# One stage for the first cross attention of a Perceiver stack: another order of products, maxima, buffers and blocks

## The chip, the cores and the metric

One core of a Trainium2 chip runs the whole program. Times are device microseconds of one execution; the median of the runs shown is 1796.43 us. The profiled execution is another one and has its own time.

## The reference, cut to what matters

The program computes two layers of a Perceiver (512 latent tokens of width 512, context of 8192 rows of width 512). Only the first step of the first layer is touched: cross attention of 16 heads of width 32.

```python
x = x + _L0_xattn_ref(_layernorm(x), ctx, ctx, W_q, W_k, W_v, W_o)   # the step that is changed
x = x + _L0_attn_ref(_layernorm(x), ...)                             # a dynamic convolution follows
...
def _L0_xattn_ref(query, key, value, W_q, W_k, W_v, W_o):
    q, k, v = proj(query, W_q), proj(key, W_k), proj(value, W_v)     # (x @ W.T), split into 16 heads of 32
    p = softmax(einsum('bhqd,bhkd->bhqk', q, k) / sqrt(32))
    return einsum('bhqk,bhkd->bhqd', p, v) @ W_o.T
```

## The kernel before, in words

Products of fp32 numbers are made of rounded halves: each operand is cut into a high part (ACT, a cast) and a low part (the difference, DVE or POOL), and `split_product` (line 41) adds three products for each tile of 128 rows. A projection of one 128x512 tile is 12 matmuls; half of one is 6, called a half product here.

`context_maxima` runs over 16 chunks of 512 context rows. For each chunk TensorE makes four key tiles and then four value tiles, each as two half products, into PSUM banks 6 and 7 by turns. ACT copies a finished key tile (line 330, the high part) or value tile (341), DVE takes a key tile's low part (386), POOL cuts the next chunk's context (355, 357) and makes the differences of the two halves of a key tile's columns (360). SP stores keys and values to DRAM and loads the next chunk's context (lines 301 to 308).

In the same loop the row maxima of the scores are found, by pairs of heads. For each of 32 pairs of a chunk TensorE makes two score products, one against the second half of the chunk and one against the differences (line 403), in a slot of two banks; three slots serve all pairs in turn. ACT keeps the excess of the first half over the second (318), DVE adds it to the second half and takes the maximum (371). TensorE may use a slot again when DVE has read the pair three before. After each half product, two pairs are issued: in a chunk's value tiles those of its first two head groups, in the next chunk's key tiles those of its last two. A chunk's pairs begin with its value tiles, and the last chunk's second half of pairs (16) follows the last product alone.

`context_mixing` begins when all maxima are read and all keys and values are stored. DVE reduces the maxima over the chunks (532, 541), TensorE transposes them (576), DVE negates and cuts them (544 to 548), and SP copies them as two further rows into the stack of queries (504); TensorE's first score product waits for all eight of these DMAs. Then 64 units (4 head groups by 16 chunks) run: scores (587), exponentials on ACT (526), mixing with the values (606), sums of the exponentials on DVE (557, 560) and TensorE (593). Four buffers of keys and values are filled by SP (493, 497).

A block of the program ends there, and all engines meet. In the next block `finish_cross` loads W_o and x again, inverts the sums (691), spreads them to the heads (710), multiplies, cuts, and makes the output projection and the sum into x (702). The same block prepares the convolution's weights (`convolution_zeros`, `convolution_weights`): memsets on DVE (818 to 820), small loads by SP (838 to 860), gates on ACT (882, 883) and DVE (889 to 901). `dynamic_convolution` begins with the normalisation of x (113), which stands behind the gates in DVE's program.

Each engine runs its instructions in the order in which the program lists them; waits are on semaphores. All loads and stores are issued by SP on one queue.

Of the kernel before, what the change touches and what calls it, by code (L numbers as in the profile page):

```python
# [134 lines left out]
QUADS = HEADS // HPG * KT  # L135
PAIRS = 2 * QUADS
# [6 lines left out]
BATCH = 2  # L143

def maxima_of(c):

    before = [(c - 1, g, t) for g in (2, 3) for t in range(KT)] if c > 0 else []
    own = [(c, g, t) for g in (0, 1) for t in range(KT)] if c < CHUNKS else []  # L150
    return before, own

def quad_number(c, g, t):
    return QUADS * c + KT * g + t

class Queries:

    def __init__(self, nc, s):
        self.qs = s.sb("qs", [P, HEADS // HPG, HPG, TOK], F32R)
        self.mxc = s.sb("mxc", [P, KT, HEADS, CHUNKS], F32)
        self.keys = nc.dram_tensor("ctx_keys", (2, HEADS // HPG, P, CTX), F32).ap()
        self.values = nc.dram_tensor("ctx_values", (HEADS // HPG, CHUNKS, P, KT * P), F32).ap()
        self.bank = s.stack.enter_context(nc.psum_tensor(f"{s.tag}_bank", [P, 8, 512], F32))

def context_maxima(nc, I, keep, block):
# [4 lines left out]
    ident, ident_made, Q = keep["ident"], keep["ident_made"], keep["queries"]  # L174
    qs, mxc, bank = Q.qs, Q.mxc, Q.bank
    with ExitStack() as stack:
        s = Scope(nc, stack, "cm", keep["stages"])
        wk = [s.sb(f"wk{i}", [P, KT, D], F32R) for i in range(2)]
        wv = [s.sb(f"wv{i}", [P, KT, D], F32R) for i in range(2)]
        q_hi = s.sb("q_hi", [P, KT, TOK], F32R)  # L180
        ctx_raw = s.sb("ctx_raw", [P, 2, HALF_TILES, CHUNK], F32)
        ctx, k_cut, v = [None, None], [None, None], [None, None]

        def room(i):
            ctx[i] = [s.sb(f"ctx{i}{p}", [P, KT, CHUNK], F32R) for p in range(2)]
            k_cut[i] = [s.sb(f"k_cut{i}{p}", [P, KT, CHUNK + (1 - p) * HALF], F32R) for p in range(2)]
            v[i] = s.sb(f"v{i}", [P, KT, KT, P], F32)

        room(0)
        x_in, wq_in, wk_in, wv_in = s.sem("x_in"), s.sem("wq_in"), s.sem("wk_in"), s.sem("wv_in")  # L190
        ctx_in, cut_hi, cut_lo = [s.sem(f"ctx_in{i}") for i in range(2)], s.sem("cut_hi"), s.sem("cut_lo")
        normed_n, rooted, turned = s.sem("normed_n"), s.sem("rooted"), s.sem("turned")
        wq_hi, wq_lo, wk_hi, wk_lo, wv_hi, wv_lo = (s.sem(f"w{n}_{p}") for n in "qkv" for p in ("hi", "lo"))
        xt_hi, xt_lo, q_full, q_hi_n, q_lo_n, stacked = (s.sem("xt_hi"), s.sem("xt_lo"), s.sem("q_full"), s.sem("q_hi_n"),
                                                         s.sem("q_lo_n"), s.sem("stacked"))
        k_full, k_hi_n, k_lo_n, v_full, v_n = s.sem("k_full"), s.sem("k_hi_n"), s.sem("k_lo_n"), s.sem("v_full"), s.sem("v_n")
        k_stored, v_stored = [s.sem(f"k_stored{i}") for i in range(2)], [s.sem(f"v_stored{i}") for i in range(2)]
        k_diff, max_full, max_cut, max_read = s.sem("k_diff"), s.sem("max_full"), s.sem("max_cut"), s.sem("max_read")
        Q.stored = [(stacked, 16 * 3 * HPG)] + [(n[i], count * CHUNKS // 2) for i in range(2) for n, count in ((k_stored, 32), (v_stored, 16))]
        Q.max_read = max_read  # L200

        with ExitStack() as early:
            p = Scope(nc, early, "prep", keep["stages"])
            x = p.sb("x", [P, KT, D], F32)
            raw = [p.sb(f"raw{i}", [P, KT, D], F32) for i in range(2)]
            wq = [p.sb(f"wq{i}", [P, KT, D], F32R) for i in range(2)]
            stats = p.sb("st", [P, KT, 6], F32), p.sb("mv", [P, KT, 2], F32), p.sb("root", [P, 3, KT], F32)
            xt = [p.sb(f"xt{i}", [P, KT, TOK], F32R) for i in range(2)]
            q_lo = p.sb("q_lo", [P, KT, TOK], F32R)

            @block.sync
            def _(sp):
                sp.dma_start(x[:], rows(I["x"])).then_inc(x_in, 16)
                sp.dma_start(raw[0][:], rows(I["L0_xattn_W_q"])).then_inc(wq_in, 16)
                sp.dma_start(raw[1][:], rows(I["L0_xattn_W_k"])).then_inc(wk_in, 16)
                for piece in range(2):
                    sp.dma_start(ctx_raw[:, piece], rows(I["ctxT"])[:, HALF_TILES * piece:HALF_TILES * (piece + 1), 0:CHUNK]).then_inc(ctx_in[piece], 16)
                sp.wait_ge(wq_lo, KT)
                sp.dma_start(raw[0][:], rows(I["L0_xattn_W_v"])).then_inc(wv_in, 16)
                sp.wait_ge(q_lo_n, KT)  # L220
                for j in range(HPG):
# [4 lines left out]
            def _(act):  # L226
# [3 lines left out]
                for k in range(KT):  # L230
                    nc.scalar.copy(wq[0][:, k, :], raw[0][:, k, :]).then_inc(wq_hi, 1)
# [1938 lines left out]
```

## Time and profile before

| | |
|---|---|
| runs shown | 1796.43 us median of 3 (1792.94 to 1796.8) |
| the profiled execution | 1795.42 us, of which the profile's span is 1793.6 us |
| busy in the span | PE 1559.8 us (87%), DVE 1358.5 (76%), ACT 1134.1 (63%), POOL 320.4 (18%) |
| first cross attention | from the start to about 1163 us |
| dynamic convolution and all that follows | from 1166 us |

Busy time of PE (TensorE) counts matmuls whose ends are modelled, so a busy engine is not an engine at its peak. Times in the trace are from the span's start.
### The profile page before, as it was taken

To read this page: it belongs to the slowest core of one execution; us is meant where nothing else is said; L and a number is where in the kernel's file an instruction comes from.
4 is the path that set the end of the run, shared out by engine and by line. 5 is a ranking of instruction groups with operands and counts; after the bars stand their busy time and mean duration, and the time that the engine had idled before them with its cause. 6 is when DMAs were issued, how large, how long until landed. Compare 5 with 4: busy or idle time off the path is not lost. (4 is left out here: it accounts for less than half of the span.)

```text
span 1793.6 us, 23821 instructions
## 1 busy us (share of the span) xinstructions
PE 1559.8 (87%) x8181; PEld 896.0 (50%) x8184; DVE 1358.5 (76%) x3171; ACT 1134.1 (63%) x2150; POOL 320.4 (18%) x299
## 2 busy tenths in 40 slices
PE   6799999999998899999999999676534669789797
PEld 5466666666664344444444444353311545553676
DVE  3477777777778699999999999769678475487542
ACT  3466666666666799999999999362280325466331
POOL 3332422323321000000000000253042510320000
PEclk9899999999998799999999999888756768889998
DMA  5433334334331755554555543510200640360320
GB/s 162 143 142 127 114 137 141 132 107 138 141 118 72 166 135 121 128 128 124 130 123 125 133 119 77 176 75 1 95 0 0 163 109 2 92 156 1 117 94 24
DMA packets 103596, 192.27 MB, mean 107 GB/s; under 512 B 9012, under 2 KB 13140, under 8 KB 102964
## 3 DMA queue, kind: packets, MB, share of 16 engines
q1 hardware_dynamic: 103476, 190.75, 37.0%
q8 instruction: 66, 1.08, 0.3%
q14 instruction: 54, 0.44, 0.1%
HBM read 123.38 MB, written 51.42 MB: 97 GB/s over the span
## 5 line engine op out<-in xcount | busy, mean ns | idle before, releaser
L526 ACT ACTIVATE mix_probs<-l0x_bank 128x512 f32<-128x512 f32 x1024 | 509.1, 626 | 26.3 <-PE l0x_bank L587 26.3
L371 DVE CUSTOM_DVE_ANT_0 cm_above<-l0x_bank,cm_above 128x256 f32<-128x256 f32 x1024 | 372.9, 421 | 127.3 <-ACT cm_above L318 126.9
L560 DVE TENSOR_TENSOR mix_psums<-mix_psums,mix_probs 128x2048 f32<-128x2048 f32 x192 | 440.1, 2292 | 20.8 <-ACT mix_probs L526 1.1
L318 ACT ACTIVATE cm_above<-l0x_bank 128x512 f32<-128x512 f32 x512 | 280.1, 601 | 126.5 <-PE l0x_bank L403 126.0
L587 PE MATMUL l0x_bank<-l0x_qs,mix_ks 98*128 98x512 f32 x1024 | 282.4, 418 | 8.8 <-DMA l0x_qs<-mix_nm 8.6
L587 PEld LDWEIGHTS l0x_bank<-l0x_qs,mix_ks 98*128 98x128 f32 x1024 | 183.9, 189 | 173.8 <-ACT mix_probs L526 82.8
L606 PE MATMUL l0x_bank<-mix_probs,mix_v 128*32 128x512 f32 x2048 | 246.8, 600 | 0.0
L41 PE MATMUL l0x_bank<-cm_wv,cm_ctx 128*128 128x512 f32 x768 | 214.3, 414 | 0.0
L41 PE MATMUL l0x_bank<-cm_ctx,cm_wk 128*128 128x512 f32 x768 | 210.7, 411 | 1.4 <-DVE prep_q_lo L272 1.4
L41 PEld LDWEIGHTS l0x_bank<-cm_wv,cm_ctx 128*128 128x128 f32 x768 | 135.4, 189 | 54.9 <-issue 31.4
L41 PEld LDWEIGHTS l0x_bank<-cm_ctx,cm_wk 128*128 128x128 f32 x768 | 134.7, 188 | 55.1 <-issue 31.3
L403 PE MATMUL l0x_bank<-cm_k_cut,cm_q_hi 32*128 32x512 f32 x1024 | 139.8, 504 | 14.4 <-POOL cm_k_cut L360 12.5
L606 PEld LDWEIGHTS l0x_bank<-mix_probs,mix_v 128*32 128x32 f32 x2048 | 56.8, 109 | 120.2 <-issue 101.5
L403 PEld LDWEIGHTS l0x_bank<-cm_k_cut,cm_q_hi 32*128 32x128 f32 x1024 | 54.7, 184 | 111.0 <-issue 87.3
L686 POOL TENSOR_TENSOR l0o_w<-l0o_raw,l0o_w 128x512 fp32r<-128x512 f32 x4 | 5.0, 1271 | 558.6 <-ACT l0o_w L676 558.6
L355 POOL CAST cm_ctx<-cm_ctx_raw 128x512 fp32r<-128x512 f32 x60 | 36.9, 615 | 320.4 <-DMA cm_ctx_raw<-ctxT 320.4
L371 DVE DVE_READ_ACCUMULATOR2_ANT l0x_mxc<- 128x1 f32 x1024 | 85.1, 83 | 0.0
L557 DVE TENSOR_TENSOR mix_psums<-mix_probs 128x2048 f32<-128x2048 f32 x32 | 73.2, 2287 | 13.5 <-ACT mix_probs L526 13.2
L357 POOL TENSOR_TENSOR cm_ctx<-cm_ctx_raw,cm_ctx 128x512 fp32r<-128x512 f32 x60 | 77.4, 1291 | 4.8
L330 ACT CAST cm_k_cut<-l0x_bank 128x512 fp32r<-128x512 f32 x64 | 37.6, 587 | 39.8 <-PE l0x_bank L41 39.8
L341 ACT COPY cm_v<-l0x_bank 128x512 f32<-128x512 f32 x64 | 37.6, 587 | 35.0 <-PE l0x_bank L41 35.0
L360 POOL TENSOR_TENSOR cm_k_cut<-cm_k_cut 128x256 fp32r<-128x256 f32 x64 | 47.4, 741 | 29.6 <-ACT cm_k_cut L330 29.6
(350 smaller groups left out, 1856.1 us busy)
## 6 DMA issues: line engine op xcount, KB each, us to landing
mix_ks<-ctx_keys SPq DMA_DIRECT2D x192, 256.0 KB, 4.2
ctx_keys<-cm_k_cut SPq DMA_DIRECT2D x32, 1024.0 KB, 4.3
cm_ctx_raw<-ctxT SPq DMA_DIRECT2D x32, 512.0 KB, 6.5
ctx_values<-cm_v SPq DMA_DIRECT2D x16, 1024.0 KB, 5.3
mix_v<-ctx_values SPq DMA_DIRECT2D x64, 256.0 KB, 2.6
w_raw<-L_ffn_w SPq DMA_DIRECT2D x2, 4096.0 KB, 14.3
gu_raw<-L_ffn_w_gate SPq DMA_DIRECT2D x3, 1024.0 KB, 5.3
gu_raw<-L_ffn_w_up SPq DMA_DIRECT2D x3, 1024.0 KB, 5.3
```

The lines of the kernel that those rows point to most:

```text
L41: ins = pe.matmul(out, w(k), x(k), start=start and n == 0, stop=stop and n == 3 * steps - 1)
L318: nc.scalar.activation(above[n % MX_SLOTS][:], bank[:, b:b + 2, HALF:], ACT.Relu).then_inc(max_cut, 1)
L330: nc.scalar.copy(k_cut[c % 2][0][:, m, 0:CHUNK], bank[:, 6 + m % 2, :]).then_inc(k_hi_n, 1)
L357: nc.gpsimd.tensor_tensor(b[1][:, k, :], raw_k, f32(b[0][:, k, :]), ALU.subtract).then_inc(cut_lo, 1)
L360: nc.gpsimd.tensor_tensor(k_cut[c % 2][0][:, k, CHUNK:], keys[:, 0:HALF], keys[:, HALF:], ALU.subtract).then_inc(k_diff, 1)
L371: nc.vector.tensor_tensor_reduce(out=rest, in0=bank[:, b + j, 0:HALF], in1=rest, scale=1.0, scalar=-FAR, op0=ALU.add, op1=ALU.max, accum_o ...
L403: ins = nc.tensor.matmul(bank[:, b + j % 2, :], q_hi[part, g, P * t:P * t + P], k_cut[c % 2][0][part, g, HALF:], start=True, stop=True)
L526: nc.scalar.activation(probs[n % NPROBS][:, j, t, :], bank[:, i % RING, :], ACT.Exp, scale=SCALE).then_inc(ring_read, 1)
L557: nc.vector.tensor_tensor(total[:], p[:, :, 0, :], p[:, :, 1, :], ALU.add).then_inc(tile_added, 2)
L560: nc.vector.tensor_tensor(total[:], total[:], p[:, :, t, :], ALU.add).then_inc(tile_added, 1)
L587: nc.tensor.matmul(bank[:, i % RING, :], ks[n % NKV][0:KROWS, j, t * P:(t + 1) * P], qs[0:KROWS, n // CHUNKS, j, :], start=True, stop=True ...
L606: ins = nc.tensor.matmul(bank[DH * j:DH * j + DH, pv, :], v[n % NKV][:, t, DH * j:DH * j + DH], probs[n % NPROBS][:, j, t, :], start=(c == ...
```

## The change

`context_maxima`, `context_mixing` and `finish_cross` become one function, `context_attention`, in one block.

- The loop is written in 32 turns of eight half products, 256 steps. Turn 0 makes the keys of chunk 0, turn 1 the keys of chunk 1, then values and keys take turns, so that the keys of chunks 1 to 14 come three turns before their values; the last turn makes the values of chunk 15. Cut context has three buffers, not two.
- The pairs begin after step 8 and are dealt out at 40 to 19 steps, so that two or three pairs follow a step; the last follows step 251. In key turns DVE takes a key tile's low part ahead of the pairs of its step. After step 254 TensorE waits for the reduced maxima and transposes them; one half product follows.
- At the start W_v and the context of chunk 1 are loaded ahead of the stack of queries, POOL cuts chunk 1 ahead of W_v's low part, and TensorE makes the first key product without a wait for the queries' low part. ACT and DVE wait for the stack of queries at the first key tile of chunk 1.
- Buffers of the mixing lie over those of the loop in the order in which these come free. SP loads keys of units 0 and 1, then values of unit 0, then the maximum's rows; a score waits only for its own group's rows.
- W_o and x are loaded before unit 4, and W_o is cut by ACT before unit 6 and by POOL. The reciprocal reads the sums in PSUM; the output projection and the sum into x stand at the end of the mixing's block.
- The convolution's zeros are set by POOL, one after the other; its weights are prepared in the next block, which no longer has the output projection.

```diff
+def product_of(turn):
+    if turn == 0:
+        return "k", 0
+    if turn == TURNS - 1:
+        return "v", CHUNKS - 1
+    return ("k", (turn + 1) // 2) if turn % 2 == 1 else ("v", (turn - 2) // 2)
+
+def pairs_after(step):
+    begun = lambda s: min(PAIRS * CHUNKS, max(0, s + 1 - FIRST_PAIRS) * 40 // 19)
+    return range(begun(step - 1), begun(step))
...
 # SP, at the start
+                    sp.dma_start(wv_raw, rows(I["L0_xattn_W_v"])).then_inc(wv_in, 16)
+                    for piece in range(2):
+                        sp.wait_ge(cut_lo, HALF_TILES * (piece + 1))
+                        sp.dma_start(ctx_raw[:, piece], rows(I["ctxT"])[:, HALF_TILES * piece:HALF_TILES * (piece + 1),
+                                                                       CHUNK:2 * CHUNK]).then_inc(ctx_in[piece], 16)
+                    sp.wait_ge(q_lo_n, KT)
...
 # SP, in the loop
+                for c in range(CHUNKS):
+                    if 1 <= c < CHUNKS - 1:
...
+                    for cv in ((c - 1,) if c < CHUNKS - 1 else (c - 1, c)):
+                        if cv >= 0:
+                            sp.wait_ge(v_n, KT * (cv + 1))
+                            sp.dma_start(values_kept.rearrange("g c p n -> c p g n")[cv],
+                                         v[cv % 2][:].rearrange("p g t d -> p g (t d)")).then_inc(v_stored[cv % 2], 16)
 # ACT, in the loop
+                for step in range(STEPS):
+                    (kind, c), m = product_of(step // HALVES), step % HALVES // 2
+                    if step % 2 == 1 and kind == "k":
+                        act.wait_ge(k_full, KT * c + m + 1)
+                        if c == 1 and m == 0:
+                            after(act, prepared)
...
+                        nc.scalar.copy(k_cut[c % 2][0][:, m, 0:CHUNK], bank[:, 6 + m % 2, :]).then_inc(k_hi_n, 1)
...
+                    for n in pairs_after(step):
                         b = 2 * (n % MX_SLOTS)
                         act.wait_ge(max_full, n + 1)
                         nc.scalar.activation(above[n % MX_SLOTS][:], bank[:, b:b + 2, HALF:], ACT.Relu).then_inc(max_cut, 1)
 # POOL
+                for k in range(KT):
+                    cut(1, k)
+                for k in range(KT):
+                    pool.wait_ge(wv_hi, k + 1)
+                    nc.gpsimd.tensor_tensor(wv[1][:, k, :], wv_raw[:, k, :], f32(wv[0][:, k, :]), ALU.subtract).then_inc(wv_lo, 1)
+                pool.wait_ge(q_full, KT)
+                for c in range(CHUNKS):
+                    differences(c)
 # DVE, behind the loop
+                dve.wait_ge(cut_lo, KT * CHUNKS)
+                nc.vector.memset(mx, 0.0).then_inc(zeroed, 1)
+                dve.wait_ge(zeroed, 1)
+                dve.wait_ge(max_read, 2 * PAIRS * CHUNKS)
...
 # TensorE, after the pairs of a step
+                        if n >= MX_SLOTS:
+                            pe.wait_ge(max_read, 2 * (n - MX_SLOTS + 1))
...
+                    if step == MAXIMA_TURN:
+                        pe.wait_ge(maxed, KT)
+                        for t in range(KT):
+                            ins = nc.tensor.transpose(bank[:, 0, t * P:(t + 1) * P], mx[:, t, :], ident[:])
+                        ins.then_inc(maxima_full, 1)
...
 # SP, in the mixing
+            sp.wait_ge(k_stored[0], 16 * CHUNKS)
+            sp.wait_ge(k_stored[1], 16 * CHUNKS)
+            load_keys(0)
+            load_keys(1)
+            after(sp, maxima_done)
+            load_values(0)
             sp.wait_ge(chained, 3)
             for g in range(G):
+                maximum_rows(g)
+            load_values(1)
+            for n in range(2, UNITS):
+                if n == 4:
+                    after(sp, all_stored)
+                    sp.dma_start(wo_raw[:], rows(I["L0_xattn_W_o"])).then_inc(wo_in, 16)
+                    sp.dma_start(x_in2[:], rows(I["x"])).then_inc(wo_in, 16)
+                load_keys(n)
+                load_values(n)
 # ACT, in the mixing
+                if n == NKV + 2:
+                    act.wait_ge(wo_in, 32)
+                    for k in range(KT):
+                        nc.scalar.copy(wo[0][:, k, :], wo_raw[:, k, :]).then_inc(wo_hi, 1)
 # DVE and TensorE, behind the mixing
+            nc.vector.reciprocal(L[:], bank[:, sums, :]).then_inc(inverted, 1)
...
+            pe.wait_ge(inverted, 1)
+            for g in range(G):
+                nc.tensor.matmul(bank[:, g, :], spread[:, g, :], L[:], start=True, stop=True).then_inc(spreaded, 1)
+            pe.wait_ge(pv_read, G)
+            outward_product(nc, pe, at, wo, at_lo, wo_lo, [bank[:, out + t, :] for t in range(KT)], out_full)
...
 def convolution_zeros(nc, c, block):
-    @block.vector
-    def _(dve):
-        nc.vector.memset(c.padded[:], 0.0).then_inc(c.taps_zero, 1)
-        nc.vector.memset(c.wc[:], 0.0).then_inc(c.zeroed, 1)
-        nc.vector.memset(c.vs[:], 0.0).then_inc(c.zeroed, 1)
+    @block.gpsimd
+    def _(pool):
+        nc.gpsimd.memset(c.padded[:], 0.0).then_inc(c.taps_zero, 1)
+        pool.wait_ge(c.taps_zero, 1)
+        nc.gpsimd.memset(c.wc[:], 0.0).then_inc(c.zeroed, 1)
+        pool.wait_ge(c.zeroed, 1)
+        nc.gpsimd.memset(c.vs[:], 0.0).then_inc(c.zeroed, 1)
+        pool.wait_ge(c.zeroed, 2)
```

## Rows read from the trace of the kernel before

**Rows 1.** Windows: stretch, length, busy time (and count) by engine, clock, DMA share, GB/s.
```profile
58.70:63.90 5.20, 5.16 (x16) 3.15 (x17) 1.57 (x9) 2.41 (x5) 5.04 (x7) 0.50 0.66 253
63.90:564.80 500.90, 500.90 (x2459) 307.18 (x2458) 390.78 (x2025) 326.63 (x613) 148.92 (x175) 1.00 0.35 125
```
**Rows 2.** Timeline: one beat of the loop, and one low part.
```profile
551.02 0.69 DVE L386 TENSOR_TENSOR cm_k_cut<-l0x_bank,cm_k_cut 128x512 fp32r<-128x512 f32 x1
...
552.48 0.51 PE L403 MATMUL l0x_bank<-cm_k_cut,cm_q_hi 32*128 32x512 f32 x4
552.59 0.59 ACT L341 COPY cm_v<-l0x_bank 128x512 f32<-128x512 f32 x1 [0.53 <-PE l0x_bank L41]
...
553.71 0.42 DVE L371 CUSTOM_DVE_ANT_0 cm_above<-l0x_bank,cm_above 128x256 f32<-128x256 f32 x1 [0.63 <-ACT cm_above L318]
...
554.51 0.53 PE L403 MATMUL l0x_bank<-cm_k_cut,cm_q_hi 32*128 32x512 f32 x4
...
555.09 0.08 DVE L371 DVE_READ_ACCUMULATOR2_ANT l0x_mxc<- 128x1 f32 x1
```
**Rows 3.** Timeline: start of the loop.
```profile
33.48 5.04 POOL L258 TENSOR_TENSOR cm_wv<-prep_raw,cm_wv 128x512 fp32r<-128x512 f32 x4 [1.50 <-ACT cm_wv L245]
33.70 11.15 PE L41 MATMUL l0x_bank<-cm_ctx,cm_wk 128*128 128x512 f32 x48 [1.45 <-DVE prep_q_lo L272]
...
51.42 0.90 SPq L301 DMA_DIRECT2D cm_ctx_raw<-ctxT  x2
...
56.05 0.61 POOL L355 CAST cm_ctx<-cm_ctx_raw 128x512 fp32r<-128x512 f32 x1 [17.53 <-DMA cm_ctx_raw<-ctxT]
...
57.96 0.72 POOL L360 TENSOR_TENSOR cm_k_cut<-cm_k_cut 128x256 fp32r<-128x256 f32 x1
...
58.74 0.80 PE L403 MATMUL l0x_bank<-cm_k_cut,cm_q_hi 32*128 32x512 f32 x4 [12.53 <-POOL cm_k_cut L360]
```
**Rows 4.** Timeline: loop's end to first score; DMA rate by 0.15, 0.175 us.
```profile
565.44 0.36 SPq L308 DMA_DIRECT2D ctx_values<-cm_v  x1
GB/s 0 0 0 0 0 0 0 0 68 300 423 382 423 355 369 382 423 382 341 396 410 341 355 382 423 355 355 110 68 0 0 0 0 0 0 0 0 0 0 0
...
582.07 1.09 PE L576 MATMUL l0x_bank<-top_ident,mix_mx 128*128 128x128 f32 x4 [3.98 <-DVE mix_mx L541]
GB/s 0 0 0 0 0 0 0 0 35 105 117 129 222 339 398 340 234 257 281 187 199 187 211 187 246 234 281 304 211 211 199 316 199 258 105 23 23 0 0 47
...
591.79 2.90 PE L587 MATMUL l0x_bank<-l0x_qs,mix_ks 98*128 98x512 f32 x6 [8.64 <-DMA l0x_qs<-mix_nm]
```
**Rows 5.** Timeline: mixing's end to the normalisation; DMA issues (KB, us to landing).
```profile
1133.78 1.07 PE L593 MATMUL l0x_bank<-mix_psums,mix_ones_at 128*32 128x512 f32 x8 [2.88 <-DVE mix_psums L560]
...
1137.09 0.29 DVE L818 MEMSET dw_padded<- 32x275 f32 x1 [1.49 <-PEq L98]
...
1141.58 3.28 DVE L691 RECIPROCAL top_L<-top_L 128x512 f32<-128x512 f32 x1
...
1147.99 0.44 SPq L853 DMA_DIRECT2D dw_base<-L_attn_base  x1
...
1160.45 2.73 DVE L702 TENSOR_TENSOR top_x<-l0o_ps_o,top_x 128x512 f32<-128x512 f32 x4 [6.12 <-PE l0o_ps_o L41]
...
1166.17 2.45 DVE L113 BATCH_NORM_STATS2 dc_st<-top_x 128x6 f32<-128x512 f32 x4
...
dw_raw<-L_attn_W_in SPq DMA_DIRECT2D x1, 1024.0 KB, 8.8
dw_base<-L_attn_base SPq DMA_DIRECT2D x1, 42.0 KB, 3.1
```
**Rows 6.** Mixing: waits (us in total, times, longest); timeline of W_o's cutting.
```profile
ACT mix_probs L526 <- PE l0x_bank L587: 26.3, 32, 1.8
...
1144.95 2.18 ACT L676 CAST l0o_w<-l0o_raw 128x512 fp32r<-128x512 f32 x4 [15.24 <-DMA top_x<-x]
...
1149.35 1.80 DVE L699 TENSOR_TENSOR l0o_at<-l0o_mixed,l0o_at 128x512 fp32r<-128x512 f32 x1
```

More of the change, by code:

```diff
@@ L143 @@
 BATCH = 2
[L146 to L166, printed above, removed]
@@ L169, in context_maxima @@
-def context_maxima(nc, I, keep, block):
-    from contextlib import ExitStack
[L174 to L209, printed above, removed]
@@ L211, in _ @@
             @block.sync
             def _(sp):
[L213 to L218, printed above, removed]
@@ L310, in _ @@
-        @block.scalar
-        def _(act):
-            def excess(quads):
-                for quad in quads:
-                    for h in range(2):
-                        n = 2 * quad_number(*quad) + h
-                        b = 2 * (n % MX_SLOTS)
-                        act.wait_ge(max_full, n + 1)
-                        nc.scalar.activation(above[n % MX_SLOTS][:], bank[:, b:b + 2, HALF:], ACT.Relu).then_inc(max_cut, 1)
-            for c in range(CHUNKS + 1):
-                before, own = maxima_of(c)
-                for m in range(KT):
-                    excess(before[2 * m:2 * m + 1])
-                    if c < CHUNKS:
+                    nc.scalar.copy(wv[0][:, k, :], wv_raw[:, k, :]).then_inc(wv_hi, 1)
@@ L330, in _ @@
                         nc.scalar.copy(k_cut[c % 2][0][:, m, 0:CHUNK], bank[:, 6 + m % 2, :]).then_inc(k_hi_n, 1)
-                    excess(before[2 * m + 1:2 * m + 2])
-                if c == CHUNKS:
-                    continue
-                if c == 0:
-                    after(act, prepared)
-                for t in range(KT):
-                    excess(own[2 * t:2 * t + 1])
-                    act.wait_ge(v_full, KT * c + t + 1)
-                    if c >= 2 and t == 0:
-                        act.wait_ge(v_stored[c % 2], 16 * (c // 2))
-                    nc.scalar.copy(v[c % 2][:, :, t, :], bank[:, 6 + t % 2, :].rearrange("p (g d) -> p g d", g=KT)).then_inc(v_n, 1)
-                    excess(own[2 * t + 1:2 * t + 2])
@@ L381, in _ @@
+            @block.vector
+            def _(dve):
+                for step in range(STEPS):
+                    (kind, c), m = product_of(step // HALVES), step % HALVES // 2
+                    if step % 2 == 1 and kind == "k":
                         if c == 1 and m == 0:
```

580 lines of the change are left out of this document (291 added, 289 removed).

## The prediction

> **What bounds the kernel now.** I read the busy time by stage first, then the order of instructions at the three seams of the first cross attention (its start, the end of its first loop, the end of its mixing), then waits and DMA issues there. In the first loop TensorE is busy in all of 500.9 us at full clock [rows 1], so a moved wait counts there only if TensorE meets it. The loop is a beat: two pairs of score products, half a key or value product, two pairs again, 2.03 us later [rows 2]. The seams are the idle places. At the start TensorE waits 12.53 us for POOL's first key difference, which stands in POOL's queue behind a tile of context that SP loaded only once the query stack had landed, at 51.42 [rows 3]; then it runs 5.2 us at 0.50 of its clock [rows 1]. After the loop, whose last product ends at 564.8, the first score product starts at 591.79 [rows 4]: 27.0 us for the last 16 pairs, the final maximum, its rows' DMA and the first keys. At the end the sums are done at 1133.78 + 1.07 = 1134.85 and the next layer's normalisation begins at 1166.17 [rows 5]: 31.3 us.
>
> **Start of the loop.** Chunk 1's context is loaded and cut before the query stack goes out. Its second piece is issued when POOL has cut chunk 0, at 33.48 - 1.50 = 31.98 [rows 3], and should land some 5 us later. One tile costs POOL 1.91 us (56.05 to 57.96 [rows 3]), so the cut ends near 41, the value weights' 5.04 us near 46.1, and the first difference (0.74 us) near 46.9. TensorE arrives earlier: the key product loses its 1.45 us wait for the queries, runs 11.15 us from 32.3 [rows 3], and half a product follows. So the first pairs start at 46.9 instead of 58.74, both behind nine half products. But ACT and DVE now meet their wait for the query stack at chunk 1's first key tile, one step after the first pairs; the stack is still done near 51.4. The evacuation (0.59 [rows 2]), the excess of pair 2 (0.5), the low part (0.69 [rows 2], behind the evacuation) and the reduction of pair 2 (0.69, two of the DVE pairs of instructions between 553.71 and 555.09 [rows 2]) then end at 53.5. Pair 5 needs pair 2's slot; in the beat it would start at 46.9 + 2 x 2.04 + 0.22 = 51.2. TensorE stalls there 2.3 us, and the beat counts as begun at 53.55 - 4.3 = 49.25: **-9.5 us**. The same row gives the cost of the slow stretch: 16 matmuls are 1.6 steps of ten, 3.2 us at the beat, in 5.2 us. Without it **-2.0 us**. Bounds of both together: -7 (stack 1 us later, clock falls again) to -14 (no stall).
>
> The clock in this term was chosen by rows: a pause of 1.45 us [rows 3] left the granted clock full until the long one. The Trainium skill ("TensorE: Matmul & The Clock Gate", section "HAM oscillation — how this bites in real kernels") says that waits between bursts send the array back to half clock, so that each burst starts cold; the two pauses of some 2 us that are left here would then cost the 2.0 us again. By the row the whole comes to 1789.5, by the rule to 1791.5.
>
> **The loop.** Products are the same 256 half steps; only the order of keys and values changes, and the third context buffer keeps POOL a turn ahead. The 512 pairs go 40 to 19 steps: 218 steps with two, 25 with three, one with one, four with none. The third pair is the cost. With three slots, pair n needs the reading of pair n-3, here the second pair of the step before. That reading ends 555.09 + 0.08 - 552.48 = 2.69 us after its step's pairs begin [rows 2], which is 0.66 us into the next step, while the third pair could start 0.44 us in. So it stalls about 0.25 us, takes 0.22 us itself, and the step is 0.47 us longer. In key turns DVE now takes the low part (0.69 us) ahead of the pairs of its step, not after them: it starts when ACT's copy ends (0.11 + 0.59 us in [rows 2]), the pairs are read 0.1 us later than before, and a second pair of the step behind a three-pair step waits 0.17 us: 0.6 us in 12 of the 25. Sum 13 x 0.47 + 12 x 0.6 = **+13.5 us**. Lower bound 25 x 0.22 = 5.5 (no stall), upper 21 (also the next pair stalls by 0.3 each time). Steps with two pairs I leave at their beat: the second pair starts 2.25 us behind the step before's, whose first is read at 2.15.
>
> **Seam to the mixing.** The last pair goes out in step 251. Behind it stand three half products of 11.15/8 = 1.39 us, four transposes (1.09 [rows 4]), one half product: 0.22 + 4.17 + 1.09 + 1.39 = 6.9 us against 4 x 2.04 = 8.2 before, -1.3. DVE's last reading and its memset and reductions take some 4.1 us, under the three products. So the last product ends at 564.8 - 9.5 - 2.0 + 13.5 - 1.3 = 565.5: no earlier than now, but with the final maximum done. What is late next is SP. Its queue is in order, and the load of the first keys stands behind the store of chunk 15's values, which waits for ACT's last copy; the change puts the keys' buffers free a turn earlier, but not their loads. From the last product: copy and store issue +0.7 (565.44 [rows 4]), data from +1.3; 1 MB takes 2.9 us, the filled slices of the first DMA row [rows 4]; then two units' keys and one unit's values, 1.75 MB at the rate of the second (1 MB in some 4.3 us, its filled slices): 7.5 us; then the maximum's rows, 0.8 us. One queue runs in order: the 1 MB weight load issued behind two others took 8.8 us to land [rows 5]. First score 12.5 us after the last product, at 578.0 instead of 591.79: **-13.8 us**, which contains all terms so far. Bounds: 8.1 us after (rows not behind the second unit's keys) and 14.
>
> **Mixing.** The same instructions, and the table load and cold start that follow the first score in both. New are W_o's four ACT copies in unit 6, 2.18 us [rows 6], in ACT's queue ahead of exponentials. ACT is all but full: it waits 26.3 us for TensorE in 32 waits, 0.8 us each [rows 6], so at most one such gap swallows a part: **+1.8 us** (0.8 to 4). W_o's and x's 2 MB pass SP ahead of unit 4's keys, three units before their use.
>
> **Seam to the convolution.** In the cross attention the reciprocal comes at 1134.9 instead of 1141.58 [rows 5]: no block end, no memsets on DVE before it. From its end to the last sum into x it was 1160.45 + 2.73 - 1144.86 = 18.3 us [rows 5], less 0.5 for a spoiled DVE subtraction (1.80 instead of 0.69 [rows 2 and 6]): x is done at 1134.85 + 3.34 + 17.8 = 1156.0, 7.2 us earlier. What goes with it is the cover: taps, gates and biases were prepared under this chain, in one block with it. Now the block ends first (1.49 us [rows 5]), and DVE's program has the gates ahead of the normalisation. SP's last small load goes out 1147.99 - 1137.09 = 10.9 us into the block, behind the memsets, now POOL's, of which I assume DVE's length; it lands 3.1 us later [rows 5], and scaling the base taps takes 0.6: normalisation 14.5 us into the block, at 1156.0 + 1.49 + 14.5 = 1172.0 instead of 1166.17: **+5.8 us**. Lower bound +2 (faster spread products), upper +11 (the 4 MB weight load behind the taps' band, which ACT waits for ahead of convolution work, also late).
>
> **Sum:** -13.8 + 1.8 + 5.8 = -6.2 on the profiled execution's 1795.42 (its span 1793.6 and 1.8 around it): 1789.2. The median of the runs shown is 1.0 above that execution, so 1789.5. What a measurement can tell from no change is 0.2%, 3.6 us.
>
> **Rivals.**
> *More is kept.* Either the third pairs do not stall (5.5 instead of 13.5: 1781.5), or rows and keys land ahead of the second unit's (8.1: 1785). For: 0.25 us is a small stall, and DVE idles 0.63 us ahead of a pair [rows 2]. Against: the slot, not DVE's time, is what is missing. 0.25.
> *W_o's split spoils the adds.* POOL's four subtractions now run beside DVE's adds, both with two inputs from SBUF; the spoiled subtraction lost 1.1 us to one POOL instruction [rows 6]. Four lose 4.4 us, and if DVE never regains them the last sum is late by that: 1794. Against: DVE has idle time in the mixing. The Trainium skill ("SBUF — State Buffer", "Who interferes with whom") has DVE wait out each whole POOL instruction in such a pair; by its rule 4 x 1.25, 1794.5. 0.13.
> *Slower: the slots run short in key turns.* The low part ahead of the pairs leaves a margin of 0.1 us (2.15 against 2.25). If ACT's copy or DVE's start is later by more than that, every step behind one of the 60 odd key steps with pairs stalls too. From 0.1 us each the gain is gone (60 x 0.1 = 6); at 0.28, 0.4 of a low part, it costs 17 us: 1806; I take 0.2, 12 us: 1801. For: these steps hold ACT's copy, DVE's low part and both pairs. Against: today's beat has the same work and no shown wait. 0.17.
> *It does not do what it says*, in part, is my forecast already: the keys are not ahead of the last values. Forecast case: 0.45, own range 1784 to 1794.
>
> **How the numbers follow.** Faster: 0.33 of the forecast's 0.45, all 0.25 of the second, little of the third: 0.59. Same: 0.11, 0.11 and 0.02: 0.24. Slower: 0.01 and 0.01, and 0.15 of the slot case: 0.17. Range 1780 (third pairs free) to 1799 (slots half way short); the bounds of the terms lie within it but for the rarest together.
>
> **What will show it.** Right: first pairs near 47 and a TensorE wait for the DVE reading of a pair at 51; some 25 short waits of that kind in the loop; last product near 565; one TensorE wait of 12 us for the maximum's rows' DMA; W_o's copies in unit 6; a gap of some 14 us between the block's first instruction and the normalisation. Wrong: a wait of TensorE for DVE in most key steps, a first score within 8 us of the last product, or a normalisation within 10 us of the block's start.

## The result, and where the time went

The changed kernel takes 1810.94 us (median of 4, 1809.04 to 1811.47), the kernel before 1794.93 us (median of the 4 runs beside it): ratio 1.0084, 95% interval 1.0069 to 1.0099. It is slower by 0.8%, and 1789.5 with a range to 1799 was predicted. The profiled execution has a span of 1807.3 us, 13.7 us more than before.

Three points divide it (distances in us, from the traces):

| | before | predicted | after | after against the prediction |
|---|---|---|---|---|
| start to the first score | 591.79 | 578.0 | 597.65 | +19.7 |
| first score to the sums' end | 543.05 | 544.85 | 545.86 | +1.0 |
| sums' end to the normalisation | 31.3 | 37.1 | 38.69 | +1.6 |
| normalisation to the end | 627.5 | 627.5 | 625.05 | -2.4 |

The last line moves with the granted clock of the later layers: 625.05 us here, 628.0 to 632.7 in the seven runs below that have the same program there. So experiments on the first stage are read at positions in the trace as well as at medians.

**Start.** Timeline of the changed kernel: start in us, duration, engine, line, operation, tiles, count, and in brackets the idle time before it and what ended it.

```profile
45.70 0.50 PE L467 MATMUL l0x_bank<-cm_k_cut,cm_q_hi 32*128 32x512 f32 x4 [1.03 <-POOL cm_k_cut L368]
...
52.18 0.59 ACT L351 CAST cm_k_cut<-l0x_bank 128x512 fp32r<-128x512 f32 x1 [4.86 <-DMA l0x_qs<-prep_q_lo]
...
54.33 0.80 PE L467 MATMUL l0x_bank<-cm_k_cut,cm_q_hi 32*128 32x512 f32 x2 [4.09 <-DVE l0x_mxc L410]
```

The first pairs come 13.0 us earlier than in [rows 3]. Then ACT waits for the stack of queries, and behind it TensorE pauses 4.09 us at the sixth pair, where 2.3 was predicted. The windows of the stretches that follow (length, busy time and count by engine, clock, DMA share, GB/s) show what the pause cost besides:

```profile
45.70:53.70 8.00, 4.54 (x22) 2.66 (x22) 2.26 (x10) 2.61 (x6) 2.66 (x4) 1.00 0.99 256
53.70:60.53 6.83, 6.20 (x17) 3.90 (x18) 4.57 (x24) 2.81 (x6) 0.36 (x1) 0.50 0.89 299
60.53:582.20 521.67, 517.88 (x2473) 320.65 (x2471) 406.48 (x2084) 332.05 (x625) 150.50 (x173) 1.00 0.33 118
```

The clock stood at 0.50 for 6.83 us, from the last 0.6 us of the pause on, as it did in [rows 1]. The sixth pair and the two steps behind it, up to the product at 61.52, took 7.19 instead of 4.5 us: 2.7 lost.

**Loop.** The same kernel, two steps of a key turn:

```profile
158.00 0.51 PE L467 MATMUL l0x_bank<-cm_k_cut,cm_q_hi 32*128 32x512 f32 x4
158.11 0.59 ACT L351 CAST cm_k_cut<-l0x_bank 128x512 fp32r<-128x512 f32 x1 [0.58 <-PE l0x_bank L41]
...
158.73 0.69 DVE L402 TENSOR_TENSOR cm_k_cut<-l0x_bank,cm_k_cut 128x512 fp32r<-128x512 f32 x1 [0.19 <-ACT cm_k_cut L351]
...
159.34 0.41 DVE L410 CUSTOM_DVE_ANT_0 cm_above<-l0x_bank,cm_above 128x256 f32<-128x256 f32 x1
...
160.02 0.42 DVE L410 CUSTOM_DVE_ANT_0 cm_above<-l0x_bank,cm_above 128x256 f32<-128x256 f32 x1
160.03 0.41 PEld L467 LDWEIGHTS l0x_bank<-cm_k_cut,cm_q_hi 32*128 32x128 f32 x4 [0.37 <-DVE l0x_mxc L410]
160.03 0.72 PE L467 MATMUL l0x_bank<-cm_k_cut,cm_q_hi 32*128 32x512 f32 x4
```

Four matmuls are two pairs: 0.51 us when both go out at once, 0.72 when the second waits 0.22. The waits are too short to be shown in brackets. Before, the same two pairs take 0.51 and 0.53 [rows 2]. All 1024 matmuls of pairs and all 1024 readings are in both traces, so each pair's start can be set beside the reading that freed its slot. Steps from 61.52 on, against the mean step of the kernel before, 2.04 us:

| steps | count | mean us | sum against 2.04 |
|---|---|---|---|
| two pairs, even, key turns | 52 | 2.176 | +7.1 |
| two pairs, even, value turns | 55 | 2.128 | +4.9 |
| two pairs, odd | 106 | 2.02 | -2.0 |
| three pairs | 25 | 2.73 | +17.1 |

27.1 us against 13.5 predicted. In a late pair the matmul starts 0.055 us behind the reading where it has one wait, and 0.147 us where it has two: two pairs of the same head group and query tile make a quad, and the pair that opens one (h = 0) waits for POOL's difference as well. After the first three-pair step such a pair is second in its step, which never happened before. And in every odd step of a key turn the first reading starts 0.14 us behind the excess, in all others 0.03.

**Seam to the mixing.** The window from the last product to the first score, then the timeline.

```profile
582.25:597.65 15.40, 0.01 (x2) 0.03 (x1) 0.80 (x8) 0.58 (x1) 3.55 (x2) 0.63 0.95 211
...
582.90 0.36 SPq L333 DMA_DIRECT2D ctx_values<-cm_v  x1
...
583.39 4.21 SPq L513 DMA_DIRECT2D mix_ks<-ctx_keys  x6
...
587.65 0.45 SPq L520 DMA_DIRECT2D mix_v<-ctx_values  x1
588.14 4.44 SPq L525 DMA_DIRECT2D l0x_qs<-mix_nm  x8
...
597.65 8.02 PE L642 MATMUL l0x_bank<-l0x_qs,mix_ks 98*128 98x512 f32 x16 [15.39 <-DMA l0x_qs<-mix_nm]
```

The final maximum is ready (DVE's last cut of it starts at 582.08), but its rows are issued only at 588.14, behind the store of the last values, six loads of keys and one of values, and the first score has them 9.5 us later: 15.4 us after the last product. In [rows 4] the rows were the last wait, too.

**Mixing.** W_o's split, in a timeline from 649 us on, and single subtractions and adds out of it:

```profile
649.78 2.23 ACT L566 CAST mix_wo<-mix_wo_raw 128x512 fp32r<-128x512 f32 x4
650.55 9.96 POOL L555 TENSOR_TENSOR mix_wo<-mix_wo_raw,mix_wo 128x512 fp32r<-128x512 f32 x4 [64.01 <-ACT mix_wo L566]
...
651.69 3.17 DVE L610 TENSOR_TENSOR mix_psums<-mix_psums,mix_probs 128x2048 f32<-128x2048 f32 x1
652.67 3.31 POOL L555 TENSOR_TENSOR mix_wo<-mix_wo_raw,mix_wo 128x512 fp32r<-128x512 f32 x1
...
656.02 3.35 DVE L607 TENSOR_TENSOR mix_psums<-mix_probs 128x2048 f32<-128x2048 f32 x1 [1.16 <-ACT mix_probs L575]
```

The four subtractions take 2.16, 3.31, 1.27 and 3.33 us here (1.23 each in the convolution's weights below, with no add beside them), and three adds 3.17, 3.35 and 3.19. Alone the adds take 2.29 us (next group, 700 to 1100 us: busy us, mean ns), and fill 97% of that stretch with the add that opens each sum. So the three adds lose 2.84 us, as much as the mixing is longer than before (2.8). Unit 7 starts 11.46 us behind unit 6, 7.93 before; from unit 1 on all other distances agree within 0.1 us. The clock also stood at 0.50 for 3.4 us here; of the eight kernels that split W_o at this place, the four with this dip take 545.9 to 547.4 us for the mixing, the four without it 545.2 to 546.0, on average 1.1 us less.

```profile
L610 DVE TENSOR_TENSOR mix_psums<-mix_psums,mix_probs 128x2048 f32<-128x2048 f32 x145 | 332.4, 2292 | 15.1
```

**Seam to the convolution.** x is done 21.7 us behind the sums (28.3 before):

```profile
1142.03 1.48 PE L650 MATMUL l0x_bank<-mix_psums,mix_ones_at 128*32 128x512 f32 x8 [2.88 <-DVE mix_psums L610]
...
1162.57 2.66 DVE L629 TENSOR_TENSOR top_x<-l0x_bank,mix_x_in 128x512 f32<-128x512 f32 x4 [6.74 <-PE l0x_bank L41]
...
1166.62 0.32 POOL L814 MEMSET dw_padded<- 32x275 f32 x1 [506.10 <-POOLq L98]
...
1174.62 4.92 POOL L872 TENSOR_TENSOR dw_w<-dw_raw,dw_w 128x512 fp32r<-128x512 f32 x4 [3.10 <-ACT dw_w L878]
...
1182.20 2.47 DVE L113 BATCH_NORM_STATS2 dc_st<-top_x 128x6 f32<-128x512 f32 x4
...
1202.85 1.91 ACT L737 ACTIVATE w_q<-w_raw 128x2048 bf16<-128x2048 f32 x1 [8.65 <-DMA w_raw<-L_ffn_w]
...
1213.60 0.16 DVE L747 TENSOR_SCALAR w_mean<-dc_ps_a 128x1 f32<-128x1 f32 x1 [9.04 <-PE dc_ps_a L742]
...
1213.91 2.53 DVE L1036 TENSOR_SCALAR dw_raw<-dc_xp,dw_based 128x512 f32<-128x512 f32 x3
```

The normalisation stands 15.6 us behind the block's start. Further down, ACT waits for the 4 MB of feed-forward weights, their mean comes 9 us late, and only then DVE's base taps start, 48.7 us behind x. Before they started at 1198.05, 34.9 us behind x at 1163.18:

```profile
1197.74 0.16 DVE L751 TENSOR_SCALAR w_mean<-dc_ps_a 128x1 f32<-128x1 f32 x1 [7.58 <-PE dc_ps_a L746]
...
1198.05 1.68 DVE L1037 TENSOR_SCALAR dw_raw<-dc_xp,dw_based 128x512 f32<-128x512 f32 x3
```

From x to the end the execution takes 642.0 us after, 630.5 before: 11.6 us lost.

### The profile page after: what moved, and what is told of

Read it like the earlier page. It is cut to its first block and busy times, and to the rows that moved or that the text cites. A ratio compares the mean times of both kernels' runs of the same rounds, so it can differ in the third digit from the quotient of the medians.

```text
span 1807.3 us, 23821 instructions
## 1 busy us (share of the span) xinstructions
PE 1570.3 (87%) x8181; PEld 906.6 (50%) x8184; DVE 1358.1 (75%) x3167; ACT 1131.7 (63%) x2150; POOL 330.9 (18%) x302
## 5 line engine op out<-in xcount | busy, mean ns | idle before, releaser
L642 PE MATMUL l0x_bank<-l0x_qs,mix_ks 98*128 98x512 f32 x1024 | 283.6, 419 | 16.9 <-DMA l0x_qs<-mix_nm 15.4
L467 PE MATMUL l0x_bank<-cm_k_cut,cm_q_hi 32*128 32x512 f32 x1024 | 151.9, 495 | 8.9 <-DVE l0x_mxc L410 7.0
L467 PEld LDWEIGHTS l0x_bank<-cm_k_cut,cm_q_hi 32*128 32x128 f32 x1024 | 66.1, 182 | 105.9 <-issue 53.4
L402 DVE TENSOR_TENSOR cm_k_cut<-l0x_bank,cm_k_cut 128x512 fp32r<-128x512 f32 x64 | 44.3, 692 | 29.8 <-ACT cm_k_cut L351 28.7
```

The costliest lines, as they stand in the source:

```text
L402: nc.vector.tensor_tensor(k_cut[c % 2][1][:, m, :], bank[:, 6 + m % 2, :], f32(k_cut[c % 2][0][:, m, 0:CHUNK]), ALU.subtract).then_inc(k_l ...
L467: ins = nc.tensor.matmul(bank[:, slot + j % 2, :], q_hi[part, g, P * t:P * t + P], k_cut[cn % 2][0][part, g, HALF:], start=True, stop=True)
L642: nc.tensor.matmul(bank[:, i % RING, :], ks[n % NKV][0:KROWS, j, t * P:(t + 1) * P], qs[0:KROWS, n // CHUNKS, j, :], start=True, stop=True ...
```

## The experiments

Each kernel is the changed one with the edit shown. Ratios are against the kernel before, run beside it (medians of 1795 to 1797 us); the changed kernel stands at 1.0084.

### One wait per head group

```diff
-                        if h == 0:
+                        if h == 0 and t == 0:
                             pe.wait_ge(k_diff, KT * cn + g + 1)
```

> One wait per head group in place of one per quad: TensorE waits for POOL's key difference only ahead of the first pair of a head group, not ahead of every second pair. Theory (a second wait in front of a pair that is late anyway costs 0.092 us: 0.147 instead of 0.055 us from the slot's reading to the pair): the 51 two-pair steps whose second pair opens a quad lose 0.07 us less each, the 13 third pairs that open one 0.17 us less, together 5 to 6 us; every late pair then starts 0.055 us behind the reading. Rival (a pair that opens a quad is later for another reason, such as its rows of the array or its bank): no change, 0.147 us stay.

1805.9 us, 1.0059 (1.0042 to 1.0077). The last pair in the changed kernel (its sixth stands above), then the sixth and the last here:

```profile
575.58 0.50 PE L467 MATMUL l0x_bank<-cm_k_cut,cm_q_hi 32*128 32x512 f32 x2
```
```profile
54.43 0.79 PE L467 MATMUL l0x_bank<-cm_k_cut,cm_q_hi 32*128 32x512 f32 x2 [4.05 <-DVE l0x_mxc L410]
...
571.53 0.50 PE L467 MATMUL l0x_bank<-cm_k_cut,cm_q_hi 32*128 32x512 f32 x2
```

517.10 us instead of 521.25 (54.33 to 575.58): 4.2 less. Every late third pair now starts 0.055 us behind its reading. The theory holds, its size (5 to 6 us) was too large: third pairs that open a quad start 0.64 instead of 0.73 us behind the second on average, but those that open none 0.64 instead of 0.55, since DVE's reading sets both. Of the 4.2 us, 3.3 are in steps with two pairs; the steps with three still cost 16.4.

### The low part behind the pairs

```diff
-                    if step % 2 == 1 and kind == "k":   # low part, ahead of the pairs
...
                     for n in pairs_after(step):
...
+                    if step % 2 == 1 and kind == "k":   # low part, behind the pairs
```

> DVE's low part of a key tile goes behind the pairs of its own step, as in the kernel before. Theory (the low part ahead of the pairs makes DVE's first reading of 60 key steps start 0.14 instead of 0.03 us behind ACT's excess, and TensorE meets it one step later): 60 x 0.10 = 6 us less, 5 to 8. Rival (DVE has no room, the low part then delays the readings of the next step by as much): no change, and the late readings only move from odd to even steps.

1806.5 us, 1.0062 (1.0041 to 1.0083).

```profile
53.74 0.79 PE L467 MATMUL l0x_bank<-cm_k_cut,cm_q_hi 32*128 32x512 f32 x2 [4.32 <-DVE l0x_mxc L402]
...
569.41 0.50 PE L467 MATMUL l0x_bank<-cm_k_cut,cm_q_hi 32*128 32x512 f32 x2
```

515.67 us, 5.6 less, and the first readings of odd key steps start 0.03 us behind the excess. The theory holds.

### The key buffer ahead of the third context buffer

```diff
             context_room(1)
-            context_room(2)
             key_room(1)
+            context_room(2)
...
-                            after(act, prepared)        # chunk 1's first key tile; DVE the same
+                            act.wait_ge(q_lo_n, KT)
...
+                        if c == 1 and k == 0:           # POOL, and ACT at chunk 1's first value tile
+                            after(pool, prepared)
```

> The second key buffer is laid ahead of the third context buffer, so that ACT and DVE meet no wait for the query stack at chunk 1's first key tile; the wait stands at POOL's cut of chunk 2 and at ACT's first value tile of chunk 1. Theory (that wait makes the 4.09 us pause at the sixth pair, and the pause makes the clock fall to 0.50 for 6.8 us, 2.7 us more): 6 to 7 us less, no pause, full clock from 23 us to the end of the loop. Rival 1 (the clock falls whatever the pause): 4 us less, half clock stays. Rival 2 (the sixth pair is late for another reason, POOL or the 3 MB of the stack): under 2 us less.

1805.2 us, 1.0053 (1.0035 to 1.0071). Timeline, and the window from the first pair to the end of the clock's full level:

```profile
43.75 0.51 PE L471 MATMUL l0x_bank<-cm_k_cut,cm_q_hi 32*128 32x512 f32 x4 [1.13 <-POOL cm_k_cut L370]
...
47.81 0.71 PE L471 MATMUL l0x_bank<-cm_k_cut,cm_q_hi 32*128 32x512 f32 x4
...
567.04 0.50 PE L471 MATMUL l0x_bank<-cm_k_cut,cm_q_hi 32*128 32x512 f32 x2
```
```profile
43.75:577.20 533.45, 526.23 (x2510) 325.73 (x2510) 414.07 (x2123) 337.97 (x636) 156.25 (x179) 1.00 0.36 124
```

No pause, no slow stretch: from the first to the last pair 523.3 instead of 529.9 us, 6.6 less. Pause and clock are one cost, and the wait for the stack was its cause.

### SP's order at the seam

```diff
-                    for cv in ((c - 1,) if c < CHUNKS - 1 else (c - 1, c)):
+                    for cv in (c - 1,):
...
             load_keys(0); load_keys(1); load_values(0)
             sp.wait_ge(chained, 3)
-            for g in range(G):
-                maximum_rows(g)
+            maximum_rows(0)
+            # store of chunk 15's values here; maximum_rows(1 to 3) ahead of unit 4
```

> SP loads the keys of units 0 and 1 ahead of chunk 15's value store; the maximum's rows of group 0 go out as soon as they are cut, then the store, and the rows of the other three groups before unit 4. Theory (SP's queue in its order is the whole of the 15.4 us from the last product to the first score): the first score 4 to 5 us behind the last product, 10 to 11 us less in all. Rival (it is the time of the transfers themselves, and what no longer stands ahead of the rows meets the first mixing instead): the first score comes earlier, but unit 1 begins less than 6 us earlier than now.

1799.1 us, 1.0019 (1.0003 to 1.0035).

```profile
582.79 1.22 SPq L525 DMA_DIRECT2D l0x_qs<-mix_nm  x2
...
584.05 0.44 SPq L536 DMA_DIRECT2D ctx_values<-cm_v  x1
...
585.40 2.32 PE L646 MATMUL l0x_bank<-l0x_qs,mix_ks 98*128 98x512 f32 x6 [3.16 <-DMA l0x_qs<-mix_nm]
```

The last product ends at 582.23 and the mixing takes 545.7 us, both as in the changed kernel: nothing is given back. The first score is 12.25 us earlier: so much of the 15.4 us was SP's order.

### Two pairs behind every step

```diff
-    begun = lambda s: min(PAIRS * CHUNKS, max(0, s + 1 - FIRST_PAIRS) * 40 // 19)
+    begun = lambda s: PAIRS * CHUNKS if s == STEPS - 1 else max(0, s + 1 - FIRST_PAIRS) * 2
...
-MAXIMA_TURN = STEPS - 2
+MAXIMA_TURN = STEPS - 1
```

> Two pairs behind every step and the last 16 behind the last product, so no third pairs, and the final maximum, its transposes and rows behind the loop, with all else as in the changed kernel. Theory (25 third pairs cost 17 us; the tail of 16 pairs costs 11, the maximum, transposes and cutting behind it 5 more, but SP's store and loads run under them): the last product 16 to 17 us earlier, the first score 10 to 14 us earlier. Rival (TensorE is given back nothing, since the readings stay late without the third pairs): the last product less than 8 us earlier, and the first score no earlier.

1799.9 us, 1.0016 (1.0004 to 1.0028). From the first pair to the last product's end 516.3 instead of 536.6 us, to the first score 539.0 instead of 552.0. Third pairs cost 20 us with all that they set late (the quads out of step among it), and hiding the final maximum paid for none of it, because SP's loads could not use the time.

### The normalisation first

```diff
             nc.scalar.activation(stats[2][:, 1, :], stats[2][:, 0, :], ACT.Sqrt).then_inc(rooted, 1)
+            c.cast(act)            # W_in's cast, until now ahead of the root
...
+            c.exps(act)            # the gates' exponentials, likewise; now behind the transposed copies
...
+            c.make_gates(dve)      # until now ahead of the normalisation; now behind the low parts of x
```

> In the convolution's block ACT and DVE take the normalisation ahead of the gates: on ACT the root comes before W_in's cast and the gates' exponentials behind the transposed copies, on DVE the gates come behind the low parts of the transposed x. Theory (the 15.6 us from the block's start to the normalisation are the gates' place in the order of two engines): the normalisation begins within 0.5 us of the block's start, the input projection at the block's start + 13 us (POOL's low part of W_in) instead of + 26, and 11 to 13 us less in all. Rival (the loads set the pace: 4 MB of feed-forward weights land 36 us into the block and ACT's sums of them stand ahead of convolution work): the projection is early, but less than 6 us stay.

1810.3 us, 1.0085 (1.0061 to 1.011): nothing. The normalisation starts 1.43 us behind x, and what was won is gone at the taps:

```profile
1165.09 2.47 DVE L113 BATCH_NORM_STATS2 dc_st<-top_x 128x6 f32<-128x512 f32 x4 [1.43 <-PEq L98]
...
1201.27 1.91 ACT L737 ACTIVATE w_q<-w_raw 128x2048 bf16<-128x2048 f32 x1 [7.73 <-DMA w_raw<-L_ffn_w]
...
1212.83 0.16 DVE L747 TENSOR_SCALAR w_mean<-dc_ps_a 128x1 f32<-128x1 f32 x1 [21.45 <-PE dc_ps_a L742]
...
1213.14 1.71 DVE L1040 TENSOR_SCALAR dw_raw<-dc_xp,dw_based 128x512 f32<-128x512 f32 x3
```

DVE waits 21.45 us for the mean of weights that land 36 us into the block. The rival was right.

### The sums late, on top of it

```diff
-                w1.magnitudes(act, i)              # ahead of ACT's copies of the outer products
...
+                w1.magnitudes(act, i)              # behind the flipped copies
...
-            w1.mean(dve, ps_a[:, KT - 1, 0:1])     # ahead of the first base taps
...
+            w1.mean(dve, ps_a[:, KT - 1, 0:1])     # behind them; TensorE's total behind two spread products
```

> On top of the normalisation first: the sums of the feed-forward weights' magnitudes on ACT go behind the flipped copies, TensorE's total behind the second spread product, DVE's mean behind the first base taps, ACT's scaling between later products. Theory (what the normalisation gained was lost at the 4 MB load: it lands 35 us into the block, ACT's sums of it stand ahead of its copies and DVE's mean of it ahead of the base taps, which start 48 us behind x): the base taps start 30 to 33 us behind x (at the end of POOL's low part of W_out), and 12 to 16 us less than the changed kernel. Rival (the other loads, the band and W_out, hold the products as long): under 5 us less.

1798.0 us, 1.0003 (0.9992 to 1.0015).

```profile
1196.34 1.72 DVE L1039 TENSOR_SCALAR dw_raw<-dc_xp,dw_based 128x512 f32<-128x512 f32 x3 [5.45 <-POOL dw_w L872]
```

The taps start 33.3 us behind x, and x to the end takes 630.9 us, as in the kernel before (630.5). The seam's loss was the wait for the 4 MB load: the old block issued it 3.5 us before x was done, the new one 20 us after. No run has the sums late without the normalisation first, so the share of each in the 12 us stays open.

### W_o's copies in ACT's gaps, and behind the last exponential

```diff
-                if n == NKV + 2:                    # four copies ahead of unit 6
+                    if t == BATCH and n in (7, 9, 11, 13):   # first kernel: one copy each
...
+            for k in range(KT):                     # second kernel: behind the last exponential
```

> W_o's four copies on ACT one each into units 7, 9, 11 and 13, where ACT waits 0.79 us for TensorE, instead of all four ahead of unit 6. Theory (the copies cost 2.23 us in ACT's queue and 1.3 more by POOL's subtraction beside DVE's adds and a low clock): unit 7 begins at the same distance from unit 0 as in the kernel before less 1.2 us, and the mixing takes 542 instead of 545.9 us: 3 to 4 less. Rival (POOL's subtractions slow DVE's adds wherever they stand, and each add that is late holds ACT): 1 to 2 less.

> Only W_o's four copies are moved, from ahead of unit 6 to behind ACT's last exponential; POOL's subtractions follow them. Theory (DVE's adds fill the mixing, 7 adds of 2.37 us in every two units of 16.7, so that an add slowed by POOL's subtraction is never made good, wherever it stands; in the gaps the copies were hidden on ACT, but the adds were slowed all the same): the mixing takes 542 to 543.5 instead of 545.9 us, the projection into x is no later behind the sums, 3 us less in all. Rival (the copies and the clock's dip were the cost and the gaps failed for another reason): the mixing shorter by 2.2 us, but the projection waits for W_o's low part and gives it back.

In the gaps: 1814.5 us, 1.0099 (1.0079 to 1.012), the mixing 547.6 us; neither theory nor rival expected it to be no shorter. The four subtractions now slow four adds, by 3.61 us together. Unit 7 comes at 61.10 us behind unit 0, as wanted (before 60.87), but DVE ends group 0's adds late, and TensorE, which must not start group 1's mixing before DVE has copied group 0's, makes ACT wait 4.21 us:

```profile
740.76 0.68 DVE L614 COPY top_x<-l0x_bank 128x512 f32<-128x512 f32 x1
...
741.55 3.47 PE L663 MATMUL l0x_bank<-mix_probs,mix_v 128*32 128x512 f32 x16 [2.65 <-issue]
...
745.49 1.09 ACT L575 ACTIVATE mix_probs<-l0x_bank 128x512 f32<-128x512 f32 x2 [4.21 <-PE l0x_bank L642]
```

Behind the last exponential: 1810.4 us, 1.0068 (1.0052 to 1.0084), the mixing 544.1 us, 1.75 less, and x 20.8 us behind the sums' end, no later. Neither median can be told from the changed kernel's, but the mixing can: the three kernels with the copies at the end take 544.1 to 544.8 us for it, the eight above 545.2 to 547.4. The loss was in DVE's adds, which fill the mixing: 2.84 us in the changed kernel, 3.61 in the gaps, 0.88 at the end, where one add is still slowed (3.17 us). I took 3 us for this edit and it gave under 2.

### All edits

> Five edits together: the rooms, one wait per head group, the low part behind the pairs, SP's order at the seam, the normalisation first, and W_o's copies in the gaps. Theory (the parts are independent, and each gives what it gave by itself): 8.5 + 4.2 + 5.6 + 12.3 + 12 + 3.5 = 46 us less than the changed kernel, some 1765 to 1770. Rival (the first pairs' slots are the only limit in the loop, so one wait and the low part overlap, and the clock falls elsewhere): 30 to 36 less, 1775 to 1781.

> All of the edits that gave something: rooms, one wait per head group, low part behind the pairs, SP's order at the seam, normalisation first, sums late, and W_o's copies behind ACT's last exponential. Theory: the edits before gave 1778.6; the sums late give 12 to 16 less, and without POOL's subtractions beside DVE's adds the mixing takes 543 instead of 546.9 us: 3 to 4 less. 1760 to 1764. Rival (the adds are late for their own sake, and the taps wait for something else): 1772 to 1778.

> The same as the kernel with all edits, but two pairs behind every step and the last 16 behind the last product. Theory (25 third pairs at 0.7 us each against 16 pairs of the tail at 0.69 and 5 us of final maximum, both now with the keys already loaded): 0 to 3 us less than with third pairs. Rival (hiding the final maximum is what pays): 4 us more or worse.

The first six (with the gaps): 1778.6 us, 0.9906 (0.9887 to 0.9924): in the rival's range (1775 to 1781), not in the theory's (1765 to 1770), but not for the rival's reason. From the sixth to the last pair it takes 509.3 us; 521.25 less 2.2 (clock: 519.0 in the run with the key buffer ahead), 4.2 and 5.6 is 509.2, so the loop's causes add up. Its steps with two pairs are back at the old beat (1.2 us over 2.04 in all), and its 25 steps with three still cost 16.5. What did not come were the 12 us of the normalisation and the 3.5 of W_o's copies, which gave nothing alone. With the sums late and W_o at the end: **1771.5 us, 0.9848 (0.9832 to 0.9864)**, faster than both kernels. What I expected (1760 to 1764) was missed by 7.5 us: the mixing takes 544.25 us instead of 543, and from the second 4 MB load to the end it takes 529.1 us against 523.4 in the kernel of six edits, at a mean clock of 0.80 against 0.82. With two pairs a step: 1773.2 us, 0.9865 (0.9849 to 0.988), the same, where 0 to 3 us less were expected; from the first pair to the first score 525.7 against 523.2 us. With SP's order mended the hidden maximum is worth 2.5 us; with SP's old order it cost 13.

## Why the prediction was wrong, step by step

- **Start.** The mechanism was right in every part: first pairs at 45.70 (46.9), a pause behind the stack's wait at the sixth pair. The pause was 4.09 instead of 2.3 us, the pair 0.8 late. The clock was wrong, +2.7: I let a pause of 1.45 us that left the clock full [rows 3] speak for longer ones, and it fell in one of 4.09. The rule that I set against it ("TensorE: Matmul & The Clock Gate" of the Trainium skill, "HAM oscillation — how this bites in real kernels") agrees with this trace and with the run without the pause; pauses of some 2 us, for which I priced it, occur in neither.
- **Loop: the step that failed.** "Steps with two pairs I leave at their beat: the second pair starts 2.25 us behind the step before's, whose first is read at 2.15." There was no such margin. The 2.25 has the second pair start 0.22 us behind the first, but in the beat both go out together: four matmuls in 0.51 or 0.53 us [rows 2]. Of the kernel before, the end of the first pair's reading in that beat:

```profile
554.40 0.08 DVE L371 DVE_READ_ACCUMULATOR2_ANT l0x_mxc<- 128x1 f32 x1
```

  It ends at 554.48, and the second pair of the next step goes out at 554.54, 0.03 behind the first, which is the 0.53 in place of 0.51. The beat was bound by the slot already, in every second step (0.055 us behind the reading each time). So the low part's 0.1 us, which I had worked out and dropped, came through in full, 5.6 us, and the second wait of quads out of step, which I had not seen, 4.2 (3.3 of it in steps with two pairs). The rival "slots run short in key turns" was a part of this, for the even steps of value turns lost too (4.9 us); I gave it 0.17 for want of a shown wait. Third pairs: 17.1 instead of 13.5 (the terms 13 x 0.47 and 12 x 0.6 give 13.3), by the same 0.22. They start 0.71 us behind their step's first pair, near the 0.69 that I worked out, but lengthen the step by 0.69, where I took 0.22 off for a second pair that needs no time of its own. 13.6 in all; the two edits account for 8.7 of the 10.0 in steps with two pairs, and the rest stays open.
- **Seam to the mixing.** SP's order was named as what is late next, 12.5 us; it took 15.4. In these 15.4 us the DMAs moved 3.2 MB, 211 GB/s, where my terms have 2.75 MB at the rates of single streams in [rows 4]; that this made the 2.9 us is not shown by a run. With the terms above: 0.8 + 2.7 + 13.6 + 2.9 = 20.0, where 19.7 were measured.
- **Mixing.** +1.8 predicted, +2.8 measured. The forecast counted ACT's copies; the rival, POOL beside DVE's adds, was the one at work: 2.84 us in three adds, where it took 4.4 for four. With the copies hidden in ACT's gaps the loss stayed.
- **Seam to the convolution.** x 21.7 us behind the sums (21.1), block end 1.4 (1.49), normalisation 15.6 us into the block (14.5): right. But the normalisation was the wrong mark. The path ran through the 4 MB load, which I named only in the upper bound: the base taps start 48.7 instead of 34.9 us behind x, and from x to the end it was +11.6. From the sums' end to the end of the execution the time grew by 5.0 us, near the +5.8 forecast, but that is luck: another wait set it, and in the seven other runs with this program there it grew by 6.5 to 11.4.

## What to carry to other kernels

A beat that repeats 250 times has its margin in the gaps of 0.02 us between instructions of one kind, not in the listed waits: set each start beside the release that it needs before calling anything free. Two things moved apart (a load and the work that covers it) must be priced by the last consumer of the load, not by the first late instruction. And a resource that comes free earlier gains nothing while its load stands in the same order in a queue.

## What the runs showed of the hardware

- A second semaphore wait ahead of a matmul that is late costs 0.092 us: 0.147 instead of 0.055 us from the end of DVE's reading, alike in the 51 even two-pair steps whose second pair opens a quad; where the second wait was taken out, the late third pairs start 0.055 us behind the reading.
- POOL's subtraction and DVE's add, each with two inputs from SBUF, take turns. The subtraction that goes out at 652.67 ends 1.12 us after the add that began at 651.69, and the add ends 2.15 us after the subtraction before it; alone they take 1.23 and 2.29 us. So the adds took 3.17 to 3.35 us and the subtractions up to 3.33, where they met.
- Two DMAs of rows of one partition, issued behind the store and seven loads on the same queue, were there 9.5 us after the first was issued. Issued ahead of the store, when the seven loads had landed (the DMA rate was 0 from 580.3 us to 583.9), they were there 2.6 us after.
